# Two deformable convolutions: the sum of the three map rows is written with the nine taps side by side

## The chip, the core and the metric

One core of one Trainium2 chip. The metric is the device time of one execution in microseconds, the median of three runs. Besides the runs there is one profiled execution, from which all rows below are taken.

## The reference

The input x is a float32 map of 4 images, 32 channels, 32 rows and 32 columns. Four residual blocks run one after the other, each on the map normalised per image and channel:

```python
x = x + _L0_conv_ref(_gn(x), ...)   # block 1: deformable, 8 groups, with an up-sampled second map
x = x + _L1_conv_ref(_gn(x), ...)   # block 2: deformable 3x3, 32 to 32 channels, modulated by a mask
x = x + _L2_conv_ref(_gn(x), ...)   # block 3: plain 3x3 convolution
x = x + _L3_conv_ref(_gn(x), ...)   # block 4: deformable 3x3, 32 to 32 channels, no mask
```

Blocks 2 and 4 have the same form. For each output pixel and each of the nine taps a small convolution gives an offset; the map is read there bilinearly, and the nine samples, weighted by a 32x32 matrix per tap, are summed over taps and channels:

```python
samp = _bilinear_gather(x, y, xs)                       # [B, C, 9, H, W], zero outside
out = jnp.einsum('bckhw,ock->bohw', samp * mask, w)     # the sum over nine taps k and channels c
```

## The kernel before

In blocks 2 and 4 (`row_layer`, written once per engine) the weights are applied first: a map FC holds, for each map row, tap and output channel, the row already multiplied by that tap's matrix. A bilinear sample is then a sum over three neighbouring map rows of (horizontal interpolation) x (vertical weight).

The row loop goes over 32 output rows in 16 pairs. For each row and tap, TensorE (`products`, line 1321) multiplies the horizontal interpolation matrix HATR by three rows of FC, 96 columns: three map rows times 32 output channels. Two rows and two groups of taps (five and four) fill four PSUM banks, Z_BANK[0] to [3], one pair's worth. A bank is filled again when DVE has read it (semaphore `z_free`).

For each pair DVE (`step_of_rows`, lines 1058 to 1070) does the following in this order: four multiplications of the banks by the vertical weights ROWR (`multiply`, line 1032) into one of two buffers PRODR[0] and PRODR[1], laid out as row of the pair, tap, map row, channel; in even pairs a transpose of positions for ScalarE (`turn`, line 968); then `add_taps` (line 1043), which reduces the nine taps of the pair before, out of SUMR, into YW. So DVE sums a pair's taps one pair late.

Between the multiplications and `add_taps` POOL works on its own queue (`row_sum`, lines 442 to 451): it waits until the pair is multiplied (`z_free`) and its buffer SUMR[q] is read (`y_done`), adds map rows 0 and 1 into SUMR[q] (line 448), waits for that, and adds map row 2 (line 451), which gives `sum_ready`. After each even pair it also updates the positions for a later step (`position`, line 431). `add_taps` waits for `sum_ready` of the pair before, and a pair's first multiplication for the sum of the pair before that one, as it takes its buffer.

ScalarE makes the interpolation matrices of the next four rows (lines 657 and 662) while these are used.

From the tenth pair on, DVE has three more instructions between pairs: it transposes the first half of the result (line 1049), adds bias and map to it (line 1119 in block 2, 1124 in block 4) and takes its statistics (line 740). After the last pair DVE reduces the second row of that pair directly over products and taps (line 1093), its first row out of SUMR[1], which POOL has summed in half size (line 1096), and transposes the second half (line 1049). All that follows, the normalisation of block 3 or the end, starts from there.

SUMR[q] is laid out before as row of the pair, tap, channel: 2 x 9 x 32 values, the nine taps of one channel 32 values (128 bytes) apart. It is zeroed once ahead of each loop (lines 872 and 1142), since the first `add_taps` of a loop reads a buffer that no pair has filled.

Of the kernel before, what the change touches and what calls it, by code (L numbers as in the profile page):

```python
# [23 lines left out]
B, C, H, W = 4, 32, 32, 32  # L24
# [6 lines left out]
TAPS = K * K  # L31
# [42 lines left out]
R_WIN = 1 + 2 * R_REACH  # L74
# [8 lines left out]
R_TERMS = TAPS * C  # L83
R_PROD = TAPS * R_COLS
# [7 lines left out]
def build(nc, A, out):  # L92
# [3 lines left out]
    ALU = mybir.AluOpType  # L96
    ACT = mybir.ActivationFunctionType
    AX = mybir.AxisListType

    with ExitStack() as ctx:  # L100
# [66 lines left out]
        PRODR = [scratch[:, 0:2 * R_PROD], rowh_flat[:, 0:2 * R_PROD]]  # L167
        SUMR = [scratch[:, 2 * R_PROD + n * 2 * R_TERMS:2 * R_PROD + (n + 1) * 2 * R_TERMS] for n in range(2)]
# [156 lines left out]
        def _(pool):  # L325
# [100 lines left out]
            def row_sums(s):  # L426

                def position(row, fill):

                    pool.wait_ge(s["px_turned"], SEED + fill)  # L430
                    nc.gpsimd.tensor_tensor(  # L431
                        PX.rearrange("p (h t) -> p h t", h=R_STEP), POS[:, bass.ds(row, R_STEP), 0:TAPS],
                        TAP_X.unsqueeze(1).to_broadcast([P, R_STEP, TAPS]), ALU.add).then_inc(s["px_ready"], 1)

                pool.wait_ge(s["pos_first"], 1)
                for fill in range(3):
                    position(fill * R_STEP, fill)
                pool.wait_ge(s["pos_ready"], 1)
                pool.wait_ge(s["flag_ready"], 1)
                far = pool.value_load(FLAGI[0:1, 0:1], min_val=0, max_val=1)  # L440

                def row_sum(q, pair, n00, event0, pair0, count=2):

                    prod = PRODR[q][:, 0:count * R_PROD].rearrange("p (m y c) -> p m y c", y=R_WIN, c=C)
                    total = SUMR[q][:, 0:count * R_TERMS].rearrange("p (m c) -> p m c", c=C)
                    pool.wait_ge(s["z_free"], n00 + pair * 4 + 4 + count * 2)
                    pool.wait_ge(s["y_done"], SEED + event0 + pair)
                    nc.gpsimd.tensor_tensor(total, prod[:, :, 0, :], prod[:, :, 1, :],  # L448
                                            ALU.add).then_inc(s["sum_first"], 1)
                    pool.wait_ge(s["sum_first"], pair0 + pair + 1)  # L450
                    nc.gpsimd.tensor_tensor(total, total, prod[:, :, 2, :], ALU.add).then_inc(s["sum_ready"], 1)

                with pool.Fori(0, far * (R_NWIN - 1) + 1) as v:
                    fill0 = pool.snap(v * R_STEPS)
                    pair0 = pool.snap(v * R_PAIRS)
                    n00 = pool.snap(v * (H * 2))
                    event0 = pool.snap(v * (R_PAIRS + 2))
                    with pool.Fori(0, R_STEPS - 1) as step:
                        for q in range(2):
                            row_sum(q, pool.snap(step * 2 + q), n00, event0, pair0)  # L460
                            if q == 0:
                                position((step + 3) * R_STEP, fill0 + step + 3)

                    row_sum(0, R_PAIRS - 2, n00, event0, pair0)
                    position((R_STEPS + 2) * R_STEP, fill0 + R_STEPS + 2)
                    row_sum(1, R_PAIRS - 1, n00, event0, pair0, 1)

                pool.wait_ge(s["px_ready"], far * ((R_NWIN - 1) * R_STEPS) + R_STEPS + 3)
# [262 lines left out]
        def _(dve):  # L731
# [151 lines left out]
            s = S0  # L883
# [51 lines left out]
            for b in range(B):  # L935
                t = REL[:, b * TILES_B * NREL:(b + 1) * TILES_B * NREL]
# [18 lines left out]
            def row_layer(s, n, modulated, add_half):  # L955
# [8 lines left out]
                def turn(fill):  # L964

                    dve.wait_ge(s["px_ready"], fill + 1)
                    dve.wait_ge(s["abs_done"], SEED + fill)
                    nc.vector.transpose(  # L968
                        PXT.rearrange("p (m x) -> p m x", x=W),
                        PX.unsqueeze(2).to_broadcast([P, R_STEP * TAPS, W])).then_inc(s["px_turned"], 1)  # L970
# [69 lines left out]
                def add_taps(pairs, pair, par):  # L1040

                    dve.wait_ge(s["sum_ready"], SEED + pairs)
                    nc.vector.tensor_reduce(  # L1043
                        YW[:, bass.ds(pair * (2 * C), 2 * C)].rearrange("p (j c) -> p j c", j=2),
                        SUMR[par].rearrange("p (j t c) -> p j c t", j=2, t=TAPS), AX.X, ALU.add).then_inc(s["y_done"], 1)

                def turn_half(j):

# [4 lines left out]
                with dve.Fori(0, far * (R_NWIN - 1) + 1) as v:  # L1053
                    fill0 = dve.snap(v * R_STEPS)
                    n00 = dve.snap(v * (H * 2))
                    pair0 = dve.snap(v * R_PAIRS)

                    def step_of_rows(step, u):
                        for q in range(2):
                            pair = step * 2 + q  # L1060
                            if q == 0:
                                dve.wait_ge(s["row_made"], v * 4 + 4)
                                dve.wait_ge(s["win_added"], SEED + v)
                            dve.wait_ge(s["sum_ready"], SEED + pair0 + pair - 1)
                            for j in range(2):
                                for k in range(2):
                                    multiply(q, pair * 2 + j, k, j, n00 + pair * 4 + j * 2)
                            if q == 0:
                                turn(fill0 + step + 2)
                            add_taps(pair0 + pair, pair, 1 - q)  # L1070

                    with dve.Fori(0, R_STEPS // 4) as i:
                        for u in range(2):
                            step_of_rows(2 * i + u, u)
                    step_of_rows(R_STEPS // 2, 0)

                    with dve.If(far > 0):
                        dve.wait_ge(s["y_done"], SEED + v * events + R_PAIRS // 2 + 1)
                        nc.vector.tensor_tensor(YW[:, 2 * C:2 * C + 512], YW[:, 2 * C:2 * C + 512], YR[:, 0:512],
                                                ALU.add).then_inc(s["half_added"], 1)  # L1080
                    dve.wait_ge(s["half_added"], SEED + far * (v + 1))
                    dve.wait_ge(s["y_done"], SEED + v * events + R_PAIRS // 2 + 1)
                    turn_half(0).then_inc(s["half_done"], 1)
                    step_of_rows(R_STEPS // 2 + 1, 1)
                    dve.wait_ge(s["half_done"], v * 2 + 1)
                    add_half(0).then_inc(s["half_done"], 1)
                    step_of_rows(R_STEPS // 2 + 2, 0)
                    dve.wait_ge(s["half_done"], v * 2 + 2)
                    statistics(0, RES)
                    step_of_rows(R_STEPS // 2 + 3, 1)  # L1090

                    dve.wait_ge(s["z_free"], n00 + H * 2 + 4)
                    nc.vector.tensor_reduce(YW[:, (H + 1) * C:], PRODR[1][:, R_PROD:].rearrange("p (m c) -> p c m", c=C),
                                            AX.X, ALU.add).then_inc(s["y_done"], 1)
                    dve.wait_ge(s["sum_ready"], SEED + pair0 + R_PAIRS)
                    nc.vector.tensor_reduce(YW[:, H * C:(H + 1) * C],
                                            SUMR[1][:, 0:R_TERMS].rearrange("p (t c) -> p c t", c=C),
                                            AX.X, ALU.add).then_inc(s["y_done"], 1)
                    with dve.If(far > 0):

                        nc.vector.tensor_scalar(RELR, RELR, float(R_WIN), None, ALU.subtract).then_inc(s["rel_moved"], 1)
                        dve.wait_ge(s["rel_moved"], v + 1)
                        row_hats(v * 4 + 4)

                        dve.wait_ge(s["y_done"], SEED + (v + 1) * events)
                        nc.vector.tensor_tensor(YW[:, 2 * C + 512:], YW[:, 2 * C + 512:], YR[:, 512:HW],
                                                ALU.add).then_inc(s["rest_added"], 1)
                        dve.wait_ge(s["rest_added"], v + 1)
                        nc.vector.tensor_copy(YR[:, :], YW[:, 2 * C:]).then_inc(s["win_added"], 1)
# [400 lines left out]
```

## Time and profile before

| what | us |
|---|---|
| median of three runs | 526.12 |
| the runs | 526.14, 525.15, 526.12 |
| the profiled execution | 525.8 |
| its span, first to last instruction | 524.0 |
| busy: PE / DVE / ACT / POOL | 447.1 / 445.9 / 407.0 / 271.6 |

The span is what the profile shows; 1.8 us of the profiled execution lie around it. Busy times are sums over the whole span, whose stages have different limits, so a stage is read from its own stretch: block 2's row loop lies at 324 to 394 us and block 4's at 450 to 519 us. A duration in a timeline that covers several instructions ("x4") is that of the whole group; DVE's instructions overlap a little with the next one's start.

### The profile page before, as it was taken

What the parts mean: (1) busy time and instruction counts of PE and PEld (TensorE: products, weight loads), DVE (VectorE), ACT (ScalarE), POOL (GpSimd) and SP (SyncE); (2) the same over time, 40 slices, a digit from 0 to 9 for tenths busy, and PEclk for the clock granted to TensorE, in tenths of its full rate; (3) what the DMA queues carried; (4) which work ended last, traced back from release to release, by engine and by line L of the source; (5) the groups of instructions that cost most, each with busy time, mean ns of one, the idle gap of its engine ahead of it and who ended that gap; (6) DMA issues with size and microseconds to landing.
All of it is one profiled execution on the core that took longest, in us unless ns stands there. A gap on an engine that the chain in (4) does not pass through costs nothing.

```text
span 524.0 us, 11541 instructions
## 1 busy us (share of the span) xinstructions
PE 447.1 (85%) x3371; PEld 399.1 (76%) x3371; DVE 445.9 (85%) x719; ACT 407.0 (78%) x546; POOL 271.6 (52%) x191
## 2 busy tenths in 40 slices
PE   1695999999999999999993588999973379999993
PEld 0682899999999999999992156999970026899993
DVE  4897588999998889889996865999999877599997
ACT  5586899999999999999994597787756278787770
POOL 6144665666666666666669100667770000267773
PEclk9997899999999999999997599999995769999998
DMA  4500000000000000000000000000000000000001
GB/s 138 122 3 1 1 2 1 0 0 0 0 0 0 0 0 0 0 0 0 0 0 0 1 0 1 2 0 0 1 0 0 0 2 1 1 1 0 1 0 41
DMA packets 3504, 4.17 MB, mean 8 GB/s; under 512 B 1769, under 2 KB 2732, under 8 KB 3482
## 3 DMA queue, kind: packets, MB, share of 16 engines
q1 hardware_dynamic: 2956, 3.41, 2.4%
q10 hardware_dynamic: 528, 0.52, 0.3%
q8 instruction: 9, 0.15, 0.1%
q14 instruction: 11, 0.09, 0.1%
HBM read 2.36 MB, written 0.52 MB: 6 GB/s over the span
## 4 chain that ended last, share of the span: by engine, by line
PE 67%; DVE 15%; issue 9%; ACT 5%; POOL 2%; DMA 1%; DVEq 1%; POOLq 0%; ACTq 0%
PE PB L1215 29%; PE PB L1321 14%; PE PB L1199 6%; PE PB L1303 5%; PE PB L1230 4%; PE PB L1287 4%; DVE XR L763 3%; PE PB L1222 3%; DVE ROWH L1032 2%; PE PB L1385 1%; DVE ROWD L968 1%; ACT RELMSK L679 1%; DVE PROD L1032 1%; DVE BST L740 1%; PE PB L1168 1%
## 5 line engine op out<-in xcount | busy, mean ns | idle before, releaser
L1215 PE MATMUL PB<-ARENA,HAT 128*128 x1152 | 181.5, 300 | 0.3 <-issue 0.3
L1215 PEld LDWEIGHTS PB<-ARENA,HAT 128*128 128x128 f32 x1152 | 161.5, 190 | 3.1 <-issue 0.9
L816 DVE TENSOR_TENSOR PROD<-PB,ROWH 128x480 f32<-128x480 f32 x192 | 117.8, 652 | 22.9 <-PE PB L1215 19.8
L1321 PE MATMUL PB<-ARENA,HAT 128*128 x1152 | 130.8, 276 | 2.7 <-ACT ARENA L669 2.5
L1321 PEld LDWEIGHTS PB<-ARENA,HAT 128*128 128x128 f32 x1152 | 129.4, 192 | 4.7 <-issue 4.1
L662 ACT ACTIVATE HAT<-ROWH,PCONST 32x1152 f32<-32x1152 f32 x72 | 90.2, 1252 | 10.3 <-PE PB L1321 9.4
L522 ACT ACTIVATE HAT<-PB 128x512 f32<-128x512 f32 x153 | 85.4, 598 | 12.3 <-PE PB L1199 11.7
L397 POOL TENSOR_TENSOR PROD<-PROD 128x720 f32<-128x720 f32 x32 | 53.7, 1678 | 59.4 <-DVE PROD L816 59.4
L530 ACT ACTIVATE HAT<-HAT,PCONST 128x1024 f32<-128x1024 f32 x66 | 82.9, 1256 | 0.5
L828 DVE TENSOR_REDUCE VAL<-PROD 128x144 f32<-128x1440 f32 x64 | 78.8, 1273 | 4.8 <-DVE PROD L816 1.5
L1199 PE MATMUL PB<-ARENA,SELB 110*128 (+1 forms) x306 | 60.1, 280 | 5.0 <-ACT HAT L522 2.9
L390 POOL TENSOR_TENSOR ROWH<-ROWD,RELMSK 128x1440 f32<-128x1440 f32 (+1 forms) x18 | 45.7, 2538 | 25.7 <-ACT ROWD L542 24.9
L1287 PE MATMUL PB<-XR,CONVW 96*32 96x512 f32 x144 | 25.2, 874 | 33.1 <-DVE XR L763 33.1
L448 POOL TENSOR_TENSOR PROD<-PROD 128x576 f32<-128x576 f32 x16 | 22.5, 1409 | 54.9 <-DVE PROD L1032 54.9
L380 POOL TENSOR_TENSOR ROWD<-RELMSK,PCONST 128x1440 f32<-128x1440 f32 (+1 forms) x18 | 47.6, 2648 | 4.9 <-DVE RELMSK L937 4.7
L1032 DVE TENSOR_TENSOR PROD<-PB,ARENA 128x480 f32<-128x480 f32 x64 | 36.2, 600 | 12.5 <-PE PB L1321 12.1
L1287 PEld LDWEIGHTS PB<-XR,CONVW 96*32 96x32 f32 x144 | 5.9, 150 | 50.3 <-issue 25.7
L1199 PEld LDWEIGHTS PB<-ARENA,SELB 110*128 110x128 bf16 x306 | 29.9, 107 | 12.0 <-ACT HAT L522 4.9
L1303 PE MATMUL PB<-WR,RELMSK 128*128 128x288 f32 x128 | 33.4, 413 | 4.0 <-DVE ARENA L961 1.7
L1043 DVE TENSOR_REDUCE YW<-PROD 128x576 f32 (+1 forms) x32 | 36.8, 1151 | 0.0
L431 POOL TENSOR_TENSOR ARENA<-ARENA,PCONST 128x36 f32<-128x36 f32 x22 | 6.4, 291 | 57.6 <-DVE ARENA L998 36.7
L657 ACT ACTIVATE ROWH<-ROWD,PCONST 128x1152 f32<-128x1152 f32 x18 | 22.6, 1255 | 15.6 <-DVE ROWD L968 14.3
(153 smaller groups left out, 599.6 us busy)
## 6 DMA issues: line engine op xcount, KB each, us to landing
X<-in_x SPq DMA_DIRECT2D x1, 512.0 KB, 4.0
ARENA<-PROD SPq DMA_DIRECT2D x4, 128.0 KB, 2.9
out<-RES SPq DMA_DIRECT2D x1, 512.0 KB, 2.6
ROWD<-in_selb SPq DMA_DIRECT2D x1, 495.0 KB
TOGEN<-in_togen SPq DMA_DIRECT2D x1, 288.0 KB
WR<-in_wr SPq DMA_DIRECT2D x2, 144.0 KB, 2.3
ARENA<-RES ACTq DMA_DIRECT2D x2, 128.0 KB, 3.2
ARENA<-RES SPq DMA_DIRECT2D x2, 128.0 KB, 3.5
```

The lines of the kernel that those rows point to most:

```text
L397: nc.gpsimd.tensor_tensor(prod[:, :, 0:w // 2], prod[:, :, 0:w // 2], prod[:, :, w // 2:w], ALU.add).then_inc(s["half_sum"], 1)
L522: nc.scalar.activation(hat[:, c:c + m], D_BANK[(parity * len(CHUNKS) + k) % 2][:, 0:m], ACT.Abs).then_inc(S0["abs_done"], 1)
L530: nc.scalar.activation(hat[:, c:e], hat[:, c:e], ACT.Relu, bias=PONE, scale=-1.0).then_inc(S0["hat_done"], 1)
L662: return nc.scalar.activation(HATR[part, parity, :, :, part].rearrange("p r t m -> p (r t) m"), DXA[part, :].rearrange("p (m x) -> p m x", ...
L816: ins = nc.vector.tensor_tensor(prod.rearrange("p (m r w) -> p m r w", m=nb, w=w), z.rearrange("p (m r w) -> p m r w", m=nb, w=w), rowh.un ...
L828: nc.vector.tensor_reduce(VAL[:, t, half * VC // 2:(half + 1) * VC // 2], PROD[:, half, 0:K * BANK_COLS].rearrange("p (m w) -> p m w", w=w ...
L1032: nc.vector.tensor_tensor(PRODR[q][:, (j * TAPS + a) * R_COLS:(j * TAPS + e) * R_COLS].rearrange("p (m c) -> p m c", c=C), Z_BANK[j * 2 + ...
L1199: ins = nc.tensor.matmul(bank[:, o:o + SPX], SELB[:, f % TAPS, :], XPARTS[:, f // TAPS, bass.ds(px0, SPX)], start=True, stop=True)
L1215: ins = nc.tensor.matmul(o, lhs, rhs, start=True, stop=True)
L1287: ins = nc.tensor.matmul(D_BANK[j][b * C:(b + 1) * C, :].rearrange("p (a b) -> p a b", a=16), CONVW[n][:, ky, :], XR[:, b, 16 * j + ky:16 ...
L1303: nc.tensor.matmul(Z_BANK[y % 4][:, 0:R_TERMS], XNB[:, y, :], weights[:, :], start=True, stop=True).then_inc(s["fc_mm"], 1)
L1321: ins = nc.tensor.matmul(Z_BANK[j * 2 + k][:, (t - a) * R_COLS:(t - a + 1) * R_COLS].rearrange("p (y o) -> p y o", y=R_WIN), HATR[:, parit ...
```

## The change

The layout of SUMR becomes row of the pair, channel, tap. POOL's two additions walk the products in the same order as before, but write (and the second one also reads) the sum nine values, 36 bytes, apart from channel to channel; DVE's two reductions read the nine taps of a channel as neighbours. The sizes, the waits and the order of instructions stay the same.

```diff
 def row_sum(q, pair, n00, event0, pair0, count=2):
-    prod = PRODR[q][:, 0:count * R_PROD].rearrange("p (m y c) -> p m y c", y=R_WIN, c=C)
-    total = SUMR[q][:, 0:count * R_TERMS].rearrange("p (m c) -> p m c", c=C)
+    prod = PRODR[q][:, 0:count * R_PROD].rearrange("p (j t y c) -> p j t y c", j=count, y=R_WIN, c=C)
+    total = SUMR[q][:, 0:count * R_TERMS].rearrange("p (j c t) -> p j t c", j=count, t=TAPS)
     pool.wait_ge(s["z_free"], n00 + pair * 4 + 4 + count * 2)
     pool.wait_ge(s["y_done"], SEED + event0 + pair)
-    nc.gpsimd.tensor_tensor(total, prod[:, :, 0, :], prod[:, :, 1, :],
+    nc.gpsimd.tensor_tensor(total, prod[:, :, :, 0, :], prod[:, :, :, 1, :],
                             ALU.add).then_inc(s["sum_first"], 1)
     pool.wait_ge(s["sum_first"], pair0 + pair + 1)
-    nc.gpsimd.tensor_tensor(total, total, prod[:, :, 2, :], ALU.add).then_inc(s["sum_ready"], 1)
+    nc.gpsimd.tensor_tensor(total, total, prod[:, :, :, 2, :], ALU.add).then_inc(s["sum_ready"], 1)
...
 def add_taps(pairs, pair, par):
     dve.wait_ge(s["sum_ready"], SEED + pairs)
     nc.vector.tensor_reduce(
         YW[:, bass.ds(pair * (2 * C), 2 * C)].rearrange("p (j c) -> p j c", j=2),
-        SUMR[par].rearrange("p (j t c) -> p j c t", j=2, t=TAPS), AX.X, ALU.add).then_inc(s["y_done"], 1)
+        SUMR[par].rearrange("p (j c t) -> p j c t", j=2, t=TAPS), AX.X, ALU.add).then_inc(s["y_done"], 1)
...
     nc.vector.tensor_reduce(YW[:, H * C:(H + 1) * C],
-                            SUMR[1][:, 0:R_TERMS].rearrange("p (t c) -> p c t", c=C),
+                            SUMR[1][:, 0:R_TERMS].rearrange("p (c t) -> p c t", c=C),
                             AX.X, ALU.add).then_inc(s["y_done"], 1)
```

## Rows read from the trace of the kernel before

**Rows 1.** The page: busy tenths of PE and DVE in 40 slices.

```profile
PE   1695999999999999999993588999973379999993
DVE  4897588999998889889996865999999877599997
```

**Rows 2.** The chain of waits in block 2's row loop: start, us, what.

```profile
324.25 36.84 PE PB L1321 x324
```

**Rows 3.** Windows, first part of that loop: PE, PEld, DVE, ACT, POOL busy, clock.

```profile
332.43:361.50 29.07, 29.07 (x259) 28.82 (x259) 27.55 (x41) 23.37 (x19) 20.49 (x18) 1.00 0.00 1
```

**Rows 4.** Timeline, DVE at the end of pairs 1 and 9: start, us.

```profile
328.65 0.56 DVE L1032 TENSOR_TENSOR PROD<-PB,ARENA 128x384 f32<-128x384 f32 x1 [0.21 <-PE PB L1321]
...
361.11 0.56 DVE L1032 TENSOR_TENSOR PROD<-PB,ARENA 128x384 f32<-128x384 f32 x1 [0.24 <-PE PB L1321]
361.59 1.37 DVE L968 STREAM_TRANSPOSE ROWD<-ARENA 128x1152 f32<-128x1152 f32 x1
```

**Rows 5.** Timeline, the extra instructions of DVE in pairs 10 to 16.

```profile
367.07 0.69 DVE L1049 STREAM_TRANSPOSE RES<-YW 128x512 f32<-128x512 f32 x1
...
375.22 1.12 DVE L1119 SCALAR_TENSOR_TENSOR RES<-RES,BIAS,X 128x512 f32<-128x512 f32 x1
...
383.81 0.68 DVE L740 BATCH_NORM_STATS2 BST<-RES 128x6 f32<-128x512 f32 x1
```

**Rows 6.** Timeline, DVE at the end of block 2's loop.

```profile
388.80 2.14 DVE L1032 TENSOR_TENSOR ROWH<-PB,ARENA 128x480 f32<-128x480 f32 x4
...
390.85 1.12 DVE L1043 TENSOR_REDUCE YW<-PROD 128x64 f32<-128x576 f32 x1
...
391.89 1.59 DVE L1093 TENSOR_REDUCE YW<-ROWH 128x32 f32<-128x864 f32 x1
393.39 0.63 DVE L1096 TENSOR_REDUCE YW<-PROD 128x32 f32<-128x288 f32 x1
394.05 0.71 DVE L1049 STREAM_TRANSPOSE RES<-YW 128x512 f32<-128x512 f32 x1
```

**Rows 7.** Timeline, DVE at the end of block 4's loop.

```profile
516.27 1.14 DVE L1043 TENSOR_REDUCE YW<-PROD 128x64 f32<-128x576 f32 x1
...
519.49 0.71 DVE L1049 STREAM_TRANSPOSE RES<-YW 128x512 f32<-128x512 f32 x1
```

**Rows 8.** Groups of DVE by form: count, busy us, mean ns, idle before.

```profile
L828 DVE TENSOR_REDUCE VAL<-PROD 128x144 f32<-128x1440 f32 x32 | 52.9, 1653 | 4.8 <-DVE PROD L816 1.5
L828 DVE TENSOR_REDUCE VAL<-PROD 128x144 f32<-128x720 f32 x32 | 28.6, 893 | 0.0
...
L1043 DVE TENSOR_REDUCE YW<-PROD 128x64 f32<-128x576 f32 x16 | 18.4, 1149 | 0.0
...
L1093 DVE TENSOR_REDUCE YW<-ROWH 128x32 f32<-128x864 f32 x2 | 3.2, 1600 | 0.0
...
L1096 DVE TENSOR_REDUCE YW<-PROD 128x32 f32<-128x288 f32 x2 | 1.3, 640 | 0.0
```

**Rows 9.** Groups of POOL by form: additions of 576 and 288, memsets of XR.

```profile
L451 POOL TENSOR_TENSOR PROD<-PROD 128x576 f32<-128x576 f32 x16 | 22.6, 1415 | 1.3
L448 POOL TENSOR_TENSOR PROD<-PROD 128x576 f32<-128x576 f32 x16 | 22.5, 1409 | 54.9 <-DVE PROD L1032 54.9
...
L448 POOL TENSOR_TENSOR PROD<-ROWH 128x288 f32<-128x288 f32 x2 | 1.6, 790 | 0.5 <-DVE ROWH L1032 0.5
...
L358 POOL MEMSET XR<- 96x256 f32 x1 | 0.5, 514 | 0.0
L357 POOL MEMSET XR<- 96x256 f32 x1 | 0.3, 302 | 0.0
```

**Rows 10.** Timeline, POOL: the additions of pair 1, a position update.

```profile
329.43 1.41 POOL L448 TENSOR_TENSOR PROD<-PROD 128x576 f32<-128x576 f32 x1 [21.93 <-DVE PROD L1032]
...
330.92 1.41 POOL L451 TENSOR_TENSOR PROD<-PROD 128x576 f32<-128x576 f32 x1
...
364.74 0.25 POOL L431 TENSOR_TENSOR ARENA<-ARENA,PCONST 128x36 f32<-128x36 f32 x1
```

## The prediction

> **What bounds the kernel now.** I read the page first: the slices show four stages, and in the two row loops (blocks 2 and 4) PE and DVE both stand at nine tenths [rows 1], so the shares alone don't say which of the two a cheaper DVE step would help. The chain of waits does: from 324.25 it runs through 324 matmuls of line 1321 without a break, 36.84 us or nine pairs of map rows (36 matmuls a pair) [rows 2]; block 4 is the same picture 125.4 us later. The windows give the size of DVE's slack there: 27.55 us busy of 29.07 [rows 3]. So over the first nine pairs PE sets the pace, and DVE, which multiplies each bank that PE fills, waits a little for it.
>
> PE's pace comes from the timeline: DVE's last multiplication of pair 1 starts at 328.65 and that of pair 9 at 361.11, each after a wait for PE [rows 4]; (361.11 - 328.65) / 8 = 4.06 us a pair. DVE's work for a pair is 27.55 / 29.07 x 4.06 = 3.85 us, so its slack is 0.21 us a pair.
>
> In the last seven pairs DVE has three extra instructions, 0.69, 1.12 and 0.68 us, 2.49 us together [rows 5]. Seven pairs of slack are 1.5 us; DVE falls about 1 us behind. The tail shows it. At PE's pace the last multiplication of pair 16 could start at 328.65 + 15 x 4.06 = 389.51, and the instruction behind it 0.48 us later (361.59 - 361.11 [rows 4]), at 389.99; the trace has it at 390.85 [rows 6], 0.86 us late. After that only DVE works: the reduction of line 1043, that of line 1093, that of line 1096, then the transpose of line 1049 at 394.05 [rows 6], from which everything later follows. In block 4 the two marks are 516.27 and 519.49 [rows 7], 125.4 us on.
>
> **The change, part by part.**
> - DVE's reduction of 576 elements (32 times) and of 288 (twice). Today neighbours in the sum lie 128 bytes apart. The reductions over neighbours are those of line 828: 1440 elements in 1653 ns, 720 in 893 [rows 8]; 1.056 ns an element and 133 ns fixed. The strided ones of lines 1093 and 1096, 864 elements in 1600 ns and 288 in 640 [rows 8], give 1.67 ns an element. With neighbours 576 elements take 133 + 608 = 741 ns against 1150 now, 0.41 us less; 288 take 437 against 640, 0.20 us less. In all 32 x 0.41 + 2 x 0.20 = 13.5 us leave DVE; most of that is hidden under PE.
> - POOL's first addition (line 448) writes each element 36 bytes behind the last one. It takes 1409 ns for 576 elements and 790 for 288 [rows 9]: 2.15 ns an element. No addition of the trace writes so far apart. The nearest rows are the two memsets of XR, 256 elements each: 302 ns in whole rows (line 357), 514 ns in the two border columns (line 358), where the steps are 124 and 4 bytes in turn [rows 9]. A scattered write thus costs 0.83 ns an element more than a dense one, but at 514 / 256 = 2.0 ns it still is no slower than the addition runs. From below the cost is nothing (no reason for a gain), from above 576 x 0.83 = 0.48 us. I take nothing, as the write's own pace lies under the addition's.
> - POOL's second addition (line 451) also reads the running sum 36 bytes apart. Scattered reads cost DVE 1.67 - 1.06 = 0.61 ns an element, scattered writes cost POOL 0.83. From below nothing; from above read and write one behind the other, 0.96 us. I take 0.83 ns for the read and nothing for the write: 1.415 + 0.48 = 1.90 us.
> - Nothing else: no DMA, wait, semaphore or instruction is added. The zeroing of the sum's buffer and the first reduction over zeros do not care about the order.
>
> POOL's load per pair: both additions, 0.08 us between their starts beyond the first one's 1.41 (330.92 - 329.43 [rows 10]), and half of a position update of 0.25 us [rows 10]; the additions' sum S plus 0.21 us. Now S = 2.82 and the load 3.03; by my values S = 3.31 and 3.52; at S = 3.85 it reaches PE's 4.06. POOL stays under it, so what covers the dearer additions is PE, with 0.54 us a pair to spare. If that cover is gone, each pair lasts as long as POOL's load.
>
> The sum, per block: DVE's slack grows from 0.21 to 0.62 us a pair, 4.3 us over seven pairs, more than the extras' 2.49, so the 0.86 us of lateness goes. PE's four banks hold one pair, and the longest stretch in which DVE leaves them alone (reduction 0.74 and the extra of 1.12) is well under a pair. Then the tail: line 1043 0.41 us shorter, line 1093 unchanged (it reads the products, not the sum), line 1096 0.20 shorter. 0.86 + 0.41 + 0.20 = 1.47 us; in block 4 (516.27 against 389.99 + 125.40 = 515.39, so 0.88) 1.49. Together 2.96 us.
>
> POOL must be in time for that tail. Its first addition starts 0.78 us after the pair's last multiplication starts (329.43 against 328.65 [rows 4, 10]): for pair 15 at 389.51 - 4.06 + 0.78 = 386.23, the second at 387.72, ending at 389.62, ahead of 389.99. A position update to 389.9, then the two half-size additions, 0.79 + 0.08 + 1.03, to 391.8; line 1096 would start at 389.99 + 0.63 + 1.50 = 392.12. It fits, with 0.3 us over. The next thing to be late is that half-size sum.
>
> The profiled execution took 525.8 us (span 524.0 and 1.8 around it), 0.3 under the median of 526.12. So 522.8 for such an execution, and 526.12 - 2.96 = 523.2 for the median.
>
> The scattered write is where rows and a rule part. By the memsets [rows 9] it is slower than a dense one, yet no slower than the addition, and I charge nothing. The Trainium skill (Advanced Engine Details and Errata, Memory Cachelines) says that SBUF has lines of 16 bytes and that a stream which goes to another line with each access pays for it; 36 bytes do that with every element, on the write as on the read. DVE's reads agree: 1.67 against 1.06 ns an element [rows 8]. By that rule, charged in full at the memsets' price, both additions rise by 0.48 us and the time is that of the first rival.
>
> **The rivals.**
> 1. *The write is charged in the first addition too* (1.89 + 1.90, S = 3.79, load 4.00): POOL still just keeps up. Pair 15's sum ends at 386.23 + 1.89 + 0.08 + 1.90 = 390.10, the half-size sum at 390.35 + 1.03 + 0.08 + 1.03 = 392.49, and line 1096 starts 0.37 us later than forecast. Gain 1.1 us a block, time 523.9. For it: the memsets' 0.83 ns. Against it: their pace is under the addition's.
> 2. *Slower: POOL becomes the bound*, in its two additions. If read and write are paid one behind the other, S = 1.89 + 2.38 = 4.27 and the load 4.48 us a pair, 0.42 above PE. From the first sum at 329.43 fifteen of them end at 396.6, the half-size ones (1.03 + 1.27 + 0.08) at 399.0, and line 1049 starts at 399.5 instead of 394.05: 5.4 us a block, time 537. The point from which it costs: 329.43 + 15 x load + 2.1 = 393.59, load 4.14, S = 3.93, that is 1.1 us more than now for both additions. For it: POOL's slack is only 1 us a pair and the size is unmeasured. Against it: it takes both prices in full and in series.
> 3. *DVE does not catch up* (it waits for sums that come later than now, so its lateness stays): only the tail's 0.61 us a block, time 524.9. Against it: the added slack of 0.41 us in each of 16 pairs.
> 4. *The change doesn't do what it says*: the reduction owes its length to its outputs and not to the distance, and stays at 1150 ns; about 526.1. Against it: line 828 writes more outputs from neighbours and runs at 1.06 ns an element [rows 8].
>
> **How the numbers follow.** Forecast 0.66, rival 1 0.12, rival 2 0.12, rival 3 0.05, rival 4 0.05. The time is the forecast's, 523.2. The range reaches from the profiled execution's 522.8 less half the spread of the runs shown (0.5) to rival 3 with the same on top: 522.3 to 525.4; it leaves out rivals 2 and 4, 0.17. A measurement of this kernel can tell about 0.2%, 1.05 us, from no change: the forecast, rival 1 and rival 3 lie beyond it on the fast side (0.83, of which I move 0.02 to no change, as rival 3 is close to the bound): faster 0.81, the same 0.06, slower 0.13.
>
> **What would show it.** Line 1043 near 741 ns and line 1096 near 437: the reduction's price. Line 448 near 1.41 us and line 451 near 1.90: POOL's. DVE waiting for PE in all 16 pairs, the last multiplication about 65.3 us behind the loop's first matmul, and line 1049 about 68.3 us behind it (69.80 now): the sum. A wait of DVE for line 451 in every pair, or gaps in PE in the loops, would mean rival 2; additions of 1.9 us both, rival 1; a reduction still above 1 us, rival 4. The prediction is wrong if the two additions take more than 3.9 us together, or if the loops end no earlier although DVE idles in them.

## The result and the profile after

The changed kernel takes 521.35 us (median of six runs, 520.98 to 522.43) against 525.77 for the kernel before measured beside it: ratio 0.992, 95% interval 0.9909 to 0.993, so 3.7 to 4.8 us faster. The profiled execution took 521.03 us, its span 519.2. The forecast was a gain of 2.96 us; the measured time lies below its range.

The spans differ by 4.8 us. Block 2's loop, from its first matmul to the transpose of line 1049, takes 391.48 - 323.75 = 67.73 us instead of 394.05 - 324.25 = 69.80 [rows 2, 6]; block 4's takes 514.70 - 446.96 = 67.74 instead of 69.84. That is 4.17 us. Block 4's first matmuls and its last transpose, in the timeline after:

```profile
446.96 5.26 PE L1321 MATMUL PB<-ARENA,HAT 128*128 x45 [1.19 <-ACT ARENA L669]
...
514.70 0.71 DVE L1049 STREAM_TRANSPOSE RES<-YW 128x512 f32<-128x512 f32 x1
```

Another 0.5 is there before block 2's loop begins, in code that the change doesn't touch, and 0.1 between the loops; loops in other kernels below begin anywhere from 323.6 to 325.0.

The groups by form, after (count, busy us, mean ns, idle before):

```profile
L1043 DVE TENSOR_REDUCE YW<-PROD 128x64 f32<-128x576 f32 x16 | 11.6, 724 | 0.0
...
L1093 DVE TENSOR_REDUCE YW<-ROWH 128x32 f32<-128x864 f32 x2 | 3.2, 1622 | 0.0
L1096 DVE TENSOR_REDUCE YW<-PROD 128x32 f32<-128x288 f32 x2 | 0.9, 452 | 0.0
L451 POOL TENSOR_TENSOR PROD<-PROD 128x576 f32<-128x576 f32 x16 | 27.6, 1725 | 1.3
L451 POOL TENSOR_TENSOR PROD<-PROD,ROWH 128x576 f32<-128x576 f32 x14 | 24.8, 1769 | 1.1
...
L448 POOL TENSOR_TENSOR PROD<-PROD 128x576 f32<-128x576 f32 x16 | 22.8, 1422 | 53.5 <-DVE PROD L1032 53.5
```

Beside [rows 8, 9]: the reduction went from 1149 to 724 ns, POOL's first addition from 1409 to 1422, its second from 1415 to 1725.

The chain of waits in block 2's loop, after:

```profile
323.75 60.55 PE PB L1321 x540
```

Before, DVE took the chain over behind 324 matmuls [rows 2]; now TensorE holds it for 540, up to the last pair. The pace differs too: 60.55 / 540 = 112.1 ns a matmul against 36.84 / 324 = 113.7.

The timeline of DVE at pair 9 and at the end of block 2's loop, after:

```profile
360.19 0.56 DVE L1032 TENSOR_TENSOR PROD<-PB,ARENA 128x384 f32<-128x384 f32 x1 [0.23 <-PE PB L1321]
...
386.71 2.18 DVE L1032 TENSOR_TENSOR ROWH<-PB,ARENA 128x480 f32<-128x480 f32 x4
...
388.81 0.74 DVE L1043 TENSOR_REDUCE YW<-PROD 128x64 f32<-128x576 f32 x1
...
389.47 1.62 DVE L1093 TENSOR_REDUCE YW<-ROWH 128x32 f32<-128x864 f32 x1
391.00 0.45 DVE L1096 TENSOR_REDUCE YW<-PROD 128x32 f32<-128x288 f32 x1
391.48 0.71 DVE L1049 STREAM_TRANSPOSE RES<-YW 128x512 f32<-128x512 f32 x1
```

Counted from the loop's first matmul, line 1043 of the last pair starts at 65.06 us (66.60 before, [rows 2, 6]), 1.54 earlier; the forecast had 0.86. Behind it the steps are 0.66, 1.53 and 0.48 us against 1.04, 1.50 and 0.66 before, 0.53 less; the forecast had 0.61. So the tail came out as worked, and what was too small is what happens ahead of it.

TensorE's weight loads show where. Line 1321's own loads in block 2's loop, before and then after (count, shortest/median/longest, first to last start):

```profile
L1321 PEld LDWEIGHTS PB<-ARENA,HAT x576: 186/192/192, 324.2 to 389.4; 128*128 128x128 f32 x192
```

```profile
L1321 PEld LDWEIGHTS PB<-ARENA,HAT x575: 189/192/192, 323.8 to 387.9; 128*128 128x128 f32 x192
```

The same loads take 65.2 us before and 64.1 to 64.2 after. Before, the loads start every 112 ns except in four places, behind pairs 4, 8, 12 and 14 (counted from one), where 0.2, 0.2, 0.2 and 0.36 us are lost, 0.96 together; in block 4 it is 0.99. After, no place is left. The first of the four, in windows of before (PEld busy and count, clock):

```profile
339.40:340.21 0.81, 0.81 (x9) 1.00 0.00 0
340.21:340.54 0.33, 0.21 (x3) 1.00 0.00 0
340.54:341.40 0.86, 0.86 (x8) 1.00 0.00 0
```

A load lasts 192 ns and the next one starts 112 ns later, so a gap of 0.2 us leaves only 0.12 us of idle time in the row. That is why neither the chain of waits nor the timeline broke there. What TensorE waited for stands in the timeline of before at that place:

```profile
337.18 1.37 DVE L968 STREAM_TRANSPOSE ROWD<-ARENA 128x1152 f32<-128x1152 f32 x1
338.47 1.14 DVE L1043 TENSOR_REDUCE YW<-PROD 128x576 f32 x1
339.54 2.13 DVE L1032 TENSOR_TENSOR ROWH<-PB,ARENA 128x480 f32<-128x480 f32 x4
```

The four multiplications are those of the fourth pair. The first of them ends at 340.18; it frees the bank into which TensorE writes the first matmuls of the fifth pair. Their first weight load was due at 340.33, 0.11 us behind the one before it, and came at 340.54. So the bank came back 0.15 us ahead of time, and still too late: between its release and the load TensorE's sequencer does register work, 0.36 us in all. DVE came to that multiplication so late because the transpose of positions and the old reduction (1.37 and 1.14 us) stand between it and the multiplications of the third pair.

### The profile page after: what moved, and what is told of

The parts are those of the page before. It is cut to its first block, busy times and chain, and to the rows that moved or that the text cites. A ratio compares the mean times of both kernels' runs of the same rounds, so it can differ in the third digit from the quotient of the medians.

```text
span 519.2 us, 11541 instructions
## 1 busy us (share of the span) xinstructions
PE 443.9 (85%) x3371; PEld 398.4 (77%) x3371; DVE 435.6 (84%) x719; ACT 407.2 (78%) x546; POOL 281.7 (54%) x191
## 2 busy tenths in 40 slices
DMA packets 3504, 4.17 MB, mean 8 GB/s; under 512 B 1769, under 2 KB 2732, under 8 KB 3482
## 4 chain that ended last, share of the span: by engine, by line
PE 77%; DVE 11%; ACT 5%; issue 4%; POOL 1%; DMA 1%; DVEq 0%; ACTq 0%; POOLq 0%
PE PB L1215 29%; PE PB L1321 23%; PE PB L1199 6%; PE PB L1303 5%; PE PB L1230 4%; PE PB L1287 3%; DVE XR L763 3%; PE PB L1222 3%; PE PB L1385 1%; ACT RELMSK L679 1%; PE PB L1168 1%; DVE BST L740 1%; DVE ROWD L968 1%; DMA X<-in_x 1%; DVE HAT L896 1%
## 5 line engine op out<-in xcount | busy, mean ns | idle before, releaser
L1032 DVE TENSOR_TENSOR PROD<-PB,ARENA 128x480 f32<-128x480 f32 x64 | 37.7, 602 | 18.9 <-PE PB L1321 18.3
L448 POOL TENSOR_TENSOR PROD<-PROD 128x576 f32<-128x576 f32 x16 | 22.8, 1422 | 53.5 <-DVE PROD L1032 53.5
L1287 PE MATMUL PB<-XR,CONVW 96*32 96x512 f32 x144 | 23.5, 820 | 32.2 <-DVE XR L763 32.2
L1032 DVE TENSOR_TENSOR ROWH<-PB,ARENA 128x480 f32<-128x480 f32 x64 | 34.8, 596 | 0.0
L1303 PEld LDWEIGHTS PB<-WR,RELMSK 128*128 128x128 f32 x128 | 23.6, 190 | 14.4 <-ACT RELMSK L679 4.1
```

The source lines that it names most:

```text
L1032: nc.vector.tensor_tensor(PRODR[q][:, (j * TAPS + a) * R_COLS:(j * TAPS + e) * R_COLS].rearrange("p (m c) -> p m c", c=C), Z_BANK[j * 2 + ...
L1303: nc.tensor.matmul(Z_BANK[y % 4][:, 0:R_TERMS], XNB[:, y, :], weights[:, :], start=True, stop=True).then_inc(s["fc_mm"], 1)
```

## The experiments

All times are medians beside runs of the kernel before on the same chip (525.37, 525.75 and 525.71 us in the three sets). "Loop" is the time from a loop's first matmul to line 1049 (block 2 / block 4), "gaps" TensorE's lost time in it, both from the traces.

| kernel | us | ratio, interval | loop | gaps |
|---|---|---|---|---|
| before | 525.77 | | 69.8 / 69.8 | 0.96 / 0.99 |
| after | 521.35 | 0.992, 0.9909-0.993 | 67.7 / 67.7 | none |
| e1 DVE's part alone | 521.86 | 0.9929, 0.9916-0.9943 | 67.7 / 67.7 | none |
| e2 POOL's part alone | 526.05 | 1.0009, 1.0000-1.0018 | 70.0 / 70.1 | 1.09 / 1.14 |
| e3 five taps | 520.78 | 0.9913, 0.9900-0.9927 | 67.6 / 67.6 | none |
| e10 seven taps | 522.02 | 0.9934, 0.9917-0.9950 | 68.1 / 68.1 | none |
| e4 loop written out | 524.49 | 0.9978, 0.9969-0.9987 | 69.4 / 69.4 | 0.56 / 0.55 |
| e11 after, written out | 521.75 | 0.9920, 0.9904-0.9937 | 67.7 / 67.7 | none |
| e5 POOL + 128 | 521.97 | 0.9926, 0.9909-0.9943 | 67.8 / 67.8 | none |
| e6 POOL + 320 | 523.05 | 0.9954, 0.9939-0.9969 | 68.7 / 68.7 | none |
| e9 POOL + 576 | 535.27 | 1.0188, 1.0171-1.0205 | 74.7 / 74.7 | 4.1 / 4.1 |
| e7 last row | 521.90 | 0.9930, 0.9916-0.9943 | 67.7 / 67.7 | none |
| e8 dense between | 521.87 | 0.9929, 0.9911-0.9946 | 67.7 / 67.7 | none |

**e1, DVE's part alone.**

```diff
-        SUMR[par].rearrange("p (j t c) -> p j c t", j=2, t=TAPS), AX.X, ALU.add).then_inc(s["y_done"], 1)
+        SUMR[par].rearrange("p (j c t) -> p j c t", j=2, t=TAPS), AX.X, ALU.add).then_inc(s["y_done"], 1)
...
-        SUMR[1][:, 0:R_TERMS].rearrange("p (t c) -> p c t", c=C),
+        SUMR[1][:, 0:R_TERMS].rearrange("p (c t) -> p c t", c=C),
```

> DVE's two reductions read the nine taps as neighbours, POOL writes the sum as before; so each output is a sum of nine values of a pair, but not the nine taps of its channel. Theory (only DVE's time counts: TensorE's own pace is 36 weight loads of 112 ns, 4.03 us a pair, and before DVE gave banks back too late for it): the reduction 0.73 us, additions 1.41 us each, the loop's end (line 1049) 67.7 us behind its first matmul as in the changed kernel (69.8 before), time 521.4 us, within 0.5 of the changed kernel. Rival (POOL's dearer additions eat part of the gain): the end at 67.4 or earlier and a time under 520.8. Rival (the gain needs POOL's new pattern): 525.8.

Measured: the reduction 725 to 727 ns, the additions 1.41 us, loops 67.7, 521.86 us. DVE's cheaper reduction gives the whole gain; POOL's dearer additions take nothing of it.

**e2, POOL's part alone:** the change without its two edits in DVE.

> POOL writes the sum channel by channel, DVE's two reductions read 32 values apart as before; again each output sums nine values that are not its nine taps. Theory: additions 1.42 and 1.75 us, POOL's load 3.4 us a pair stays under TensorE's 4.03, DVE as before (1.15 us), the loop's end 69.8 us behind its first matmul, 525.8 us within 0.5. Rival (POOL's dearer additions reach DVE): the end beyond 70.1 and over 526.5. Rival (the pattern itself frees TensorE): gaps of TensorE gone and 521.4.

Measured: 526.05 us, loops 70.0 and 70.1, 0.2 us beyond what the theory had (the reduction took 1164 to 1177 ns here). The second rival is out: the pattern frees nothing. The first one's marks are not reached, though a little of it may be there: each loop is 0.24 us longer than before and its gaps 0.14 us, while the ratio's interval begins at no change. In the changed kernel no such cost shows: its loops are as long as those of e1 within 0.03 us. The gaps of e2 are just long enough to break the timeline of TensorE's weight loads:

```profile
324.77 32.48 PEld L1321 LDWEIGHTS PB<-ARENA,HAT 128*128 128x128 f32 x288 [1.64 <-issue]
357.40 16.15 PEld L1321 LDWEIGHTS PB<-ARENA,HAT 128*128 128x128 f32 x144 [0.15 <-issue]
373.72 8.12 PEld L1321 LDWEIGHTS PB<-ARENA,HAT 128*128 128x128 f32 x72 [0.17 <-issue]
382.15 7.45 PEld L1321 LDWEIGHTS PB<-ARENA,HAT 128*128 128x128 f32 x66 [0.31 <-issue]
```

At 36 loads a pair, 288 are eight pairs, 144 four and 72 two: the breaks stand behind pairs 8, 12 and 14.

**e3 and e10, fewer taps with the old layout.** The kernel before, with

```diff
-        SUMR[par].rearrange("p (j t c) -> p j c t", j=2, t=TAPS), AX.X, ALU.add).then_inc(s["y_done"], 1)
+        SUMR[par].rearrange("p (j t c) -> p j c t", j=2, t=TAPS)[:, :, :, 0:5], AX.X, ALU.add).then_inc(s["y_done"], 1)
```

and the same in line 1096; with 0:7 in e10.

> The kernel before with both reductions over five of the nine taps, 32 values apart as before; four taps are left out of every pair's sum but for each loop's last row. Same layout and POOL as before, but the reduction is about as short as in the changed kernel: 160 + 320 x 1.72 = 0.71 us. Theory (DVE's time alone): the loop's end 67.7 us behind its first matmul, 521.4 us within 0.6. Rival (what helped is the access pattern, not the time of the reduction): 525.8 us, the end at 69.8.

> The kernel before with both reductions over seven of the nine taps, 32 values apart as before; two taps are left out of every pair's sum but for each loop's last row. The reduction is 0.93 us, half way between before and the changed kernel. Theory (what the reduction gives TensorE back is a margin: the gaps are 0.2 us, so the first 0.2 us close them): at most one gap of TensorE left, the loop's end 68.2 us behind its first matmul and 522.5 us. Rival (gain in proportion to DVE's time): the end at 68.7, half of the gaps left, 523.5 us.

Measured: five taps take 695 ns a reduction and give 520.78 us and loops of 67.6; seven take 915 to 921 ns, 522.02 us and loops of 68.1. The access pattern plays no part beyond the time that it costs the reduction. And the gain isn't in proportion to it: the first 0.23 us of the 0.43 close all four gaps and bring 1.7 of the 2.1 us a loop; the rest comes behind TensorE's last load, which lies 64.2 us behind the first in e10 as in the changed kernel.

**e4 and e11, TensorE's loop written out,** in the kernel before (e4) and in the changed one (e11).

```diff
-                    with pe.Fori(0, R_STEPS // 2) as i:
+                    for i in range(R_STEPS // 2):
                         for u in range(2):
-                            step = pe.snap(2 * i + u)
+                            step = 2 * i + u
```

> The kernel before with TensorE's loop over four iterations of four pairs written out, so that no branch stands where three of its four gaps lie (behind pairs 4, 8 and 12, 0.2 us each). Theory (a bank that comes back just in time, plus 0.3 us of register work behind the loop's branch): those three gaps shrink to under 0.05, but the end follows DVE, which is late by the two gaps ahead of the extras only: the loop's end 69.4 us behind its first matmul instead of 69.8, 525.0 us. Rival (the gaps are DVE's lateness alone, the branch has no part in them): gaps and 525.8 unchanged. Rival (the branch alone): gaps gone, the end at 69.2 or earlier.

> The changed kernel with TensorE's loop written out. Theory (the loop's branch costs nothing by itself, only behind a bank that comes back just in time): TensorE has no gaps either way, the loop's end stays 67.7 us behind its first matmul, the time 521.4 us within 0.5. Rival (the branch has a price of its own): 520.6 or less.

Measured: e4 took 524.49 us with loops of 69.4; the gaps behind pairs 4, 8 and 12 are gone, one of 0.15 us has come up behind pair 13 and the one of 0.4 behind pair 14 has stayed. The weight loads of e4, to set beside 56.95 us for the same 504 loads in the kernel before:

```profile
324.72 56.50 PEld L1321 LDWEIGHTS PB<-ARENA,HAT 128*128 128x128 f32 x504 [1.36 <-issue]
381.55 8.11 PEld L1321 LDWEIGHTS PB<-ARENA,HAT 128*128 128x128 f32 x72 [0.33 <-issue]
```

e11 is as fast as the changed kernel within the scatter, with the same loop time. So TensorE's loop costs 0.2 us only where a bank comes back just in time, and nothing where there is margin. Both causes are needed for three of the four gaps: in e4 the bank for the fifth pair comes back as before, 15.9 us behind the loop's first matmul, and its first load comes 0.16 us behind that instead of 0.36, which is in time. The traces show what the loop adds there. The branch itself stands at 338.61 us in the kernel before, well ahead of the bank. But the register instruction that waits for the bank takes 165 ns at the start of an iteration (340.22 to 340.38), 42 ns at the same place in e4, and more register work follows it. Writing the loop out takes away both, so how much is due to each instruction is not shown.

**e5, e6 and e9, POOL's limit.** The changed kernel with a third addition into a buffer that nobody reads, of 128, 320 or 576 elements.

```diff
-                    pool.wait_ge(s["sum_first"], pair0 + pair + 1)
+                    nc.gpsimd.tensor_tensor(EXTRA[:, 0:128], PRODR[q][:, 0:128], PRODR[q][:, 0:128], ALU.add).then_inc(s["sum_first"], 1)
+                    pool.wait_ge(s["sum_first"], (pair0 + pair) * 2 + 2)
```

> The changed kernel with a third POOL addition of 128 elements into a buffer that nobody reads, between the two of each pair: 0.45 us more. Theory (POOL has slack up to TensorE's pace): load per pair 3.38 + 0.53 = 3.9 us, under 4.03; the loops run as in the changed kernel, only the half-size sum at the end comes up to 0.6 us late: 521.3 to 522.7 us. Rival (POOL already is on the path): about 7 us a block more, 535.

> The same with 320 elements: 0.86 us more, load per pair 4.3 us, over TensorE's 4.03. Theory (POOL then sets the pace): fifteen sums of 4.3 us from the first one on, the loop's end at about 73 us behind its first matmul instead of 67.7, 5.5 us a block, 532 us, with DVE waiting for line 451 in every pair. Rival (POOL is off the path whatever it takes): 521.4.

> The changed kernel with a third POOL addition of 576 elements into an unread buffer. Its price by the two smaller ones (402 to 454 ns for 128, 725 to 776 for 320): 1.17 to 1.25 us. Theory (POOL sets the pace once its load passes TensorE's 4.03 us): the three additions 1.42 + 1.21 + 1.73 = 4.36, with the steps between them 4.55 a pair, 0.5 us over, so 15 x 0.52 and a later half-size sum, 8 to 9 us a block: 538 to 540 us, and gaps of TensorE return. Rival (the small cost at 320 elements was no sign of a limit, POOL's lateness is absorbed): under 530.

Measured: 521.97, 523.05 and 535.27 us. The first is as forecast. At 320 the expectation was far too high: the extra addition took 0.75 us, not 0.86, and the steps between additions that I had put on top are partly not there, as some of POOL's instructions overlap. POOL's starts in e6, in the timeline two pairs apart:

```profile
341.33 1.42 POOL L449 TENSOR_TENSOR PROD<-ROWH 128x576 f32<-128x576 f32 x1
...
349.37 1.43 POOL L449 TENSOR_TENSOR PROD<-ROWH 128x576 f32<-128x576 f32 x1
```

(349.37 - 341.33) / 2 = 4.02 us, TensorE's pace. The changed kernel's additions start at the same pace, as they wait for DVE there; what differs is POOL's busy time, in windows of after and then of e6 (PE, PEld, DVE, ACT, POOL busy, clock):

```profile
340.00:384.00 44.00, 44.00 (x396) 44.00 (x396) 40.41 (x64) 35.02 (x28) 35.94 (x29) 1.00 0.00 0
```

```profile
340.00:384.00 44.00, 44.00 (x397) 44.00 (x395) 40.35 (x65) 34.73 (x28) 42.87 (x40) 1.00 0.00 0
```

In that stretch of e6 POOL waits for nothing and still keeps up: this kernel stands on the limit, with S = 1.42 + 0.75 + 1.72 = 3.9 us, and loses 1.0 us a loop, all of it in the tail, as TensorE has no gap. In e9 POOL's starts are 4.36 us a pair apart, over TensorE's pace:

```profile
350.76 1.42 POOL L449 TENSOR_TENSOR PROD<-ROWH 128x576 f32<-128x576 f32 x1
...
359.48 1.42 POOL L449 TENSOR_TENSOR PROD<-ROWH 128x576 f32<-128x576 f32 x1
```

That is (359.48 - 350.76) / 2, where 4.55 was expected, so 535.27 us stays under the 538 to 540 expected. 15 x (4.36 - 4.02) = 5.1 us of the 6.9 that a loop lasts longer than in the changed kernel; the rest lies behind it, where the half-size sum has the extra addition too. The groups of e9 name the wait:

```profile
L1045 DVE TENSOR_REDUCE YW<-PROD 128x64 f32<-128x576 f32 x16 | 11.8, 737 | 10.8 <-POOL PROD L453 10.8
```

So POOL does become the bound, beyond about 1.1 us more than before per pair; the change used 0.32 of them.

**e8, a dense buffer between POOL's additions.** The first one writes FIRST densely, the second reads it and alone writes channel by channel.

```diff
-                    nc.gpsimd.tensor_tensor(total, prod[:, :, :, 0, :], prod[:, :, :, 1, :],
+                    first = FIRST[:, q, 0:count * R_TERMS].rearrange("p (j t c) -> p j t c", j=count, t=TAPS)
+                    nc.gpsimd.tensor_tensor(first, prod[:, :, :, 0, :], prod[:, :, :, 1, :],
...
-                    nc.gpsimd.tensor_tensor(total, total, prod[:, :, :, 2, :], ALU.add).then_inc(s["sum_ready"], 1)
+                    nc.gpsimd.tensor_tensor(total, first, prod[:, :, :, 2, :], ALU.add).then_inc(s["sum_ready"], 1)
```

> The changed kernel with the sum of the first two map rows kept in a dense buffer of its own: the second addition reads it densely and is the only one that writes channel by channel. Theory (the scattered read is what costs POOL, a scattered write is free): line 448 1.41 us, line 451 1.42 us instead of 1.75; time unchanged at 521.4 within 0.5, as POOL is off the path. Rival (reading and writing scattered in one instruction is what costs): the same numbers, or line 451 between 1.42 and 1.75. Rival (the write costs in the second addition): line 451 still 1.75.

The groups of e8:

```profile
L453 POOL TENSOR_TENSOR PROD<-FIRST,PROD 128x576 f32<-128x576 f32 x16 | 22.8, 1426 | 1.3
L450 POOL TENSOR_TENSOR FIRST<-PROD 128x576 f32<-128x576 f32 x16 | 22.5, 1408 | 58.0 <-DVE PROD L1034 58.0
```

The second addition is back at 1426 ns: the 0.30 us went with the scattered read, 0.52 ns an element, and the scattered write costs 0.01 to 0.02 us. The rival that only reading and writing scattered in one instruction costs has the same numbers and stays open, as no kernel here reads scattered and writes densely. The time stays at 521.87 us, since POOL is off the path.

**e7, the last row by channel.** In the changed kernel the multiplications of each loop's last row write channel by channel too, and line 1093 reads neighbours.

```diff
-                def multiply(q, row, k, j, n0):
+                def multiply(q, row, k, j, n0, by_channel=False):
...
+                    if by_channel:
+                        to = PRODR[q][:, R_PROD:].rearrange("p (c m) -> p m c", c=C)[:, a * R_WIN:e * R_WIN, :]
...
-                    nc.vector.tensor_reduce(YW[:, (H + 1) * C:], PRODR[1][:, R_PROD:].rearrange("p (m c) -> p c m", c=C),
+                    nc.vector.tensor_reduce(YW[:, (H + 1) * C:], PRODR[1][:, R_PROD:].rearrange("p (c m) -> p c m", c=C),
```

> The changed kernel, in which the multiplications of each loop's very last row also write their products channel by channel, so that the reduction of line 1093 reads 27 neighbours. Theory: that reduction falls from 1.62 to 133 + 864 x 1.056 = 1.05 us, all of it behind TensorE's end; the two multiplications write scattered, which costs between nothing and 0.61 ns an element, 0.24 us for the last one: 0.33 to 0.57 us a block, 520.2 to 520.7 us. Rival (DVE's scattered writes cost as much as its scattered reads save): 521.4, with multiplications 0.3 us longer.

The timeline of e7 at the end of block 2's loop (line 1035 is 1032 before, 1046 is 1043, 1096 is 1093):

```profile
387.94 2.87 DVE L1035 TENSOR_TENSOR ROWH<-PB,ARENA 128x480 f32<-128x480 f32 x4
...
391.29 1.03 DVE L1096 TENSOR_REDUCE YW<-ROWH 128x32 f32<-128x864 f32 x1
```

The reduction fell by 0.58 us as expected, but the four multiplications take 2.87 us instead of 2.18: 0.69 us for 864 scattered writes, 0.80 ns each. (The two that write scattered take 1.08 and 0.93 us instead of 0.64 and 0.56, so 0.9 to 1.0 ns each by themselves; part of that falls into overlap and a short wait.) The next instruction, line 1046, starts 0.61 us later behind the loop's first matmul than in the changed kernel, which uses up what the reduction saves. The rival was right: 521.9 us, loops of 67.7. No version here is faster than the changed kernel with all nine taps.

## Why the prediction was right in its direction and too small

- **The reduction's price** held: 741 and 437 ns forecast, 724 and 452 measured.
- **POOL's price** held in kind: nothing for the write (1422 against 1409 ns), and for the read 0.31 us instead of 0.48 (1415 to 1725 ns in one buffer, 1455 to 1769 in the other). e8 shows that it goes with the read. The Trainium skill (GPSIMD Engine Reference, Performance pitfalls for Q7 kernels) puts reads with a step over 8 bytes, in kernels for that engine's cores, at 2.9 instead of 1.9 cycles per element; here 0.52 ns came on top of 2.15, a quarter rather than a half.
- **Rivals 1 and 2** did not occur. Against rival 1, POOL's write 36 bytes apart costs 13 ns for 576 elements, so the prediction's "on the write as on the read" does not hold for POOL; DVE's multiplication in e7 does pay for such a write. The mechanism of rival 2 exists: e9 is 9.6 us slower than the kernel before. Its limit, forecast at S = 3.85 to 3.93, was met at 3.9 (e6).
- **Rival 3 and rival 4**: DVE did catch up, and the reduction did what the change says. But "DVE waiting for PE in all 16 pairs" did not come: in block 2's loop after, the profile shows such a wait in seven pairs, 1, 3, 5, 7, 9, 11 and 15.
- **The step that failed** is TensorE's pace, "4.06 us a pair", and with it the term of 0.86 us. I took it between pairs 1 and 9, where DVE waited for TensorE at both ends, and read the unbroken row of 324 matmuls [rows 2] as TensorE running at its own speed. Two of the four gaps lie between those pairs. Its own pace is that of the loop without gaps, 64.2 us from the first to the last of 576 loads, 111.7 ns each or 4.02 us a pair. Over fifteen pairs that is 15 x 0.04 = 0.6 us more. Another 0.1 lies in the mark of pair 1, where DVE's last multiplication starts 0.43 us behind TensorE's last matmul, against 0.31 in pair 16 after. So 0.86 became 1.54 us; with the tail, 2.07 us a block instead of 1.47. The lower end of the range, 522.3, allowed for the spread of the runs and for no error in that pace.
- With it failed the sentence that PE sets the pace over the first nine pairs and DVE only waits. The two engines held each other: DVE waited for TensorE's banks in pairs 1, 3, 5, 7 and 9 (in the last four 0.1 to 0.3 us ahead of a multiplication), and TensorE for DVE's ahead of pairs 5 and 9. "Well under a pair" was said of the stretch after the change, and it leaves out the transpose of positions, 1.37 us. For the kernel before the full count would have shown the gap. From the first weight load of pair 4, at 336.31, DVE needs 0.87 us to begin the transpose, 1.29 from there to the reduction, 1.07 to the multiplication and 0.64 for that one: 3.87 us. With the 0.36 us from there to the next load it is 4.23, against a pair's 4.02.
- The chances for faster, the same and slower are not quite those that the rivals add up to (0.07 for the same and 0.12 for slower, where 0.06 and 0.13 stand); nothing hangs on it.
- The rest of the difference to the forecast isn't from the loops: they account for 4.17 us of the 4.4 between the medians, and the kernel before measured 525.77 here against 526.12 in the first three runs. Whether the 0.5 us ahead of block 2's loop in the profiled execution is more than scatter was not tried by itself; e1 and e7, with loops of the same length, begin theirs at 324.5 and 325.0.

## What to carry to other kernels

When two engines pass buffers to each other, compare the busy engine's mean step over the whole stretch with the step between two neighbours of its instructions: 113.7 against 112 ns pointed to the 0.96 us a loop that neither TensorE's waits nor the chain showed. A reduction that reads far apart can be turned round by the engine that writes its input, if that engine writes scattered at little extra cost and has time left; the price per element of both engines, for reads and writes apart, decides (e7 gained nothing by the same idea on DVE alone).

## What was unexpected in the hardware

- A scattered write costs DVE's multiplication 0.80 ns an element or more (e7, 108 bytes apart), more than the scattered read costs its reduction (0.61 to 0.74 ns: 1149 against 724 ns for 576). POOL's addition writes 36 bytes apart for almost nothing (1409 to 1422 ns for 576) and pays 0.52 ns an element for one read 36 bytes apart in an instruction that also writes so (e8).
- A POOL addition of 576 elements in one dense run, whose two inputs are the same data, takes 1149 to 1200 ns (e9), against 1409 for two different map rows in runs of 32 [rows 9]. Which of the two differences counts was not tried.
- A new iteration of TensorE's loop costs 0.2 us where its bank returns just in time, and nothing otherwise (e4, e11): register work stands between the bank's release and the first load.
